# Table phase and attention phase of a language-model tower in one block, with the gathers issued in a row and the layer-norm statistics spread over six steps

## What was changed

The two phases share one `Block`, so there is no barrier between them; each engine waits for named semaphores of the table phase instead (`table_end`). The gathers move into GpSimd's part of the table phase: it waits for the table stores and issues all 16 in a row, with ten semaphores instead of five. The constants (biases, rotary table) are loaded in pass 11 of the table phase, and the constant tiles are set while it runs. In the last pass VectorE adds the bias of the last table row two instructions earlier. The rotary cosine product of element 0 moves from GpSimd to VectorE. Statistics: elements 0 to 6 ahead of the steps, element 7 at the end of step 0, and two elements at the end of each of steps 1 to 4; ScalarE's square roots come in five groups instead of four. Steps 0 to 5 and 14 and 15 are written out, and 6 to 13 are the loop. TensorE's instructions stay the same in number and order.

```diff
+GROUPS = (0, 1, 2, 4, 5, 6, 8, 10, 12, 14, 16)
...
-            token_table_phase(nc, **high, **shared)
-            attention_phase(nc, **high, **shared)
...
+            with nc.Block() as block:
+                token_table_phase(nc, block=block, **high, **shared)
+                attention_phase(nc, block=block, **high, **shared)
         feed_forward_phase(nc, **shared)
...
+                elif s == 11:
+                    load_constants()
...
-            sp.wait_ge(ids_in, 16)
-            for s in table_out:
-                sp.wait_ge(s, 16 * CB)
...
             for c in range(2, CB):
                 spread_embedding(c)
+
+            pool.wait_ge(ids_in, 16)
+            for s in table_out:
+                pool.wait_ge(s, 16 * CB)
+            pool.wait_ge(row_mm, RB * CB)
+            for i in range(len(gathered)):
+                for n in range(GROUPS[i], GROUPS[i + 1]):
+                    if n == 12:
+                        pool.wait_ge(q_sign_done, NT)
+                    nc.gpsimd.indirect_dma_start(
+                        out=h[:, n], out_offset=None, in_=table,
+                        in_offset=bass.IndirectOffsetOnAxis(ap=ids[:, n:n + 1], axis=0)).then_inc(gathered[i], 16)
...
                 row(c, j)
-                ternary(s)
-                row(c, j + 1)
-                if s + 1 < NT:
+                ternary_value(s)
+                if s == NT - 1:
+                    row(c, j + 1)
+                    ternary_out(s)
+                else:
+                    ternary_out(s)
+                    row(c, j + 1)
                     ternary_scale(s + 1)
...
+        FILL = NB // 2 - 2
+
+        def table_end(eng):
+
+            eng.wait_ge(row_done, 4 * CB)
+            eng.wait_ge(q_tr, 2 * CB)
+            eng.wait_ge(q_stored, 2 * CB)
+            eng.wait_ge(wqkv_lo_done, KD)
+            eng.wait_ge(wo_lo_done, 2)
...
-            gather(range(2, 3))
             pool.wait_ge(const_in, 16 * 5)
-            rotate_cos(0)
-            gather(range(3, len(gathered)))
-            pairs(pool, NB, step)
+            table_end(pool)
+            steps(pool, step)
...
             def step(n, b):
-                if isinstance(n, int) and n == 1:
-                    deviations(4, NB, 4)
+                if is_at(n, 1):
+                    deviations(4, 8, 4)
+                elif is_at(n, FILL - 1):
+                    deviations(8, NB, 5)
...
             def step(n, b):
                 maxima(n)
                 split_max(n)
-                if isinstance(n, int) and n < 2:
-                    statistics(4 + 8 * n, 8 + 8 * n)
-                    if n == 1:
-                        add_epsilon(4, NB)
                 if not is_last(n):
                     store_q(n + 1)
...
-                if is_first(n):
-                    statistics(8, 12)
                 if has_second(n):
                     split_x(n + 2)
+                if is_first(n):
+                    statistics(7, 8)
+                    add_epsilon(4, 8)
+                elif isinstance(n, int) and n < FILL - 1:
+                    statistics(6 + 2 * n, 8 + 2 * n)
+                    if n == FILL - 2:
+                        add_epsilon(8, NB)
...
+            table_end(dve)
+            statistics(0, 1)
+            add_epsilon(0, 1)
+            inverse_deviations(0, 1, 1)
+            dve.wait_ge(rstd_done, 1)
             norm(0)
-            split_x(0)
             statistics(1, 2)
             add_epsilon(1, 2)
+            split_x(0)
             inverse_deviations(1, 2, 2)
-            dve.wait_ge(rstd_done, 2)
-            norm(1)
+            statistics(2, 4)
+            add_epsilon(2, 4)
             dve.wait_ge(const_in, 16 * 5)
             store_kv(0, 0)
             turn_key(0)
-            statistics(2, 4)
-            add_epsilon(2, 4)
+            dve.wait_ge(rstd_done, 2)
+            norm(1)
+            inverse_deviations(2, 4, 3)
+            shift(2, 4, 3)
+            statistics(4, 5)
             store_q(0)
+            dve.wait_ge(q_out, 1)
+            nc.vector.tensor_tensor(heads(r_cos[:, 0:D]), heads(qk[:, 0:D]), angle(0, 0, D), ALU.mult).then_inc(cos_done, 1)
             rotate_sin(0)
             rotate_query(0)
             rotate_key(0)
             split_x(1)
-            inverse_deviations(2, 4, 3)
-            shift(2, 4, 3)
-            dve.wait_ge(consts, 1)
-            pairs(dve, NB, step)
+            statistics(5, 7)
+            dve.wait_ge(consts, 2)
+            steps(dve, step)
```

More of the change, by code:

```diff
@@ L32, in wait @@
     eng.wait_ge(sem, value)
[L35 to L43, removed]
 def lm_tower(nc, x_ids, emb, W1, b1, W2, b2, Wq, bq, Wk, bk, Wv, bv, Wo, bo, w_gu, w_proj, out):
@@ L76, in lm_tower @@
     ang = np.outer(np.arange(T, dtype=np.float32), freq.astype(np.float32)).astype(np.float32)
-    rope = np.stack([np.repeat(np.cos(ang), 2, 1), np.repeat(np.sin(ang), 2, 1) * np.tile([-1, 1], HD // 2)], 1)
-    rope_dram = nc.inline_tensor(rope.astype(np.float32), "rope_table").ap()
+    angles = np.stack([np.repeat(np.cos(ang), 2, 1), np.repeat(np.sin(ang), 2, 1) * np.tile([-1, 1], HD // 2)], 1)
+    rope_dram = nc.inline_tensor(angles.astype(np.float32), "rope_table").ap()
     with ExitStack() as ctx:
@@ L108, in lm_tower, with token_table_phase @@
                         wo_lo=split.enter_context(nc.sbuf_tensor("wo_lo", [P, REP, D], F32R)))
-            token_table_phase(nc, **high, **shared)
-            attention_phase(nc, **high, **shared)
+            low = lambda name, shape, dt=F32: split.enter_context(nc.sbuf_tensor(name, shape, dt))
+            signal = lambda name: split.enter_context(nc.semaphore(name))
+            high.update(bqkv=low("bqkv", [P, D + 2 * KV]), bo_bc=low("bo_bc", [P, D]), rope=low("rope", [P, 2, HD]),
+                        ones=low("ones", [P, T], BF16), den_ones=low("den_ones", [P, REP, HD]),
+                        spread=low("spread", [P, REP, NG, HD]), nm_s=low("nm_s", [P, REP, NG, HD], BF16),
+                        const_in=signal("const_in"), consts=signal("consts"),
+                        gathered=[signal(f"gathered{i}") for i in range(len(GROUPS) - 1)],
+                        row_done=signal("row_done"), q_tr=signal("q_tr"), q_stored=signal("q_stored"),
+                        wqkv_lo_done=signal("wqkv_lo_done"), wo_lo_done=signal("wo_lo_done"), signal=signal)
+            with nc.Block() as block:
+                token_table_phase(nc, block=block, **high, **shared)
+                attention_phase(nc, block=block, **high, **shared)
         feed_forward_phase(nc, **shared)
-def token_table_phase(nc, x_ids, ids, emb, W1, b1, W2, b2, w_gu, Wq, Wk, Wv, Wo, table, ident, identb, w_gu_t, h,
-                      wqkv_raw, wo_raw, wqkv_hi, wqkv_lo, wo_hi, wo_lo, mask_s, mask_t, T, V, E, CB, D, VC, KD, RB, H2, KV, HD, NG, REP, **_):
+def token_table_phase(nc, block, signal, x_ids, ids, emb, W1, b1, W2, b2, w_gu, Wq, Wk, Wv, Wo, table, ident, identb, w_gu_t, h,
+                      bq, bk, bv, bo, rope_dram, bqkv, bo_bc, rope, ones, den_ones, spread, nm_s, const_in, consts, gathered,
+                      row_done, q_tr, q_stored, wqkv_lo_done, wo_lo_done,
+                      wqkv_raw, wo_raw, wqkv_hi, wqkv_lo, wo_hi, wo_lo, mask_s, mask_t, NB, T, V, E, CB, D, VC, KD, RB, H2, KV, HD, NG, REP, **_):
     ROWG = 32
+    COPIES = HD // REP
     QW = 2 * D
@@ L125, in token_table_phase @@
         sb = lambda name, shape, dt=F32: ctx.enter_context(nc.sbuf_tensor(name, shape, dt))
-        sem = lambda name: ctx.enter_context(nc.semaphore(name))
+        sem = signal
         ps = lambda name, shape, dt=F32: ctx.enter_context(nc.psum_tensor(name, shape, dt))
@@ L164, in token_table_phase @@
         hid_done, gelu_done = sem("hid_done"), sem("gelu_done")
-        row_mm, row_done = sem("row_mm"), sem("row_done")
+        row_mm = sem("row_mm")
         table_out = [sem(f"table_out{i}") for i in range(4)]
@@ L171, in token_table_phase @@
             sem("q_diff_done"), sem("q_val_done"), sem("q_keep_done"), sem("q_kept_done"), sem("q_out_done"))
-        q_tr, q_stored = sem("q_tr"), sem("q_stored")
         wqkv_in, wo_in = sem("wqkv_in"), sem("wo_in")
@@ L181, in groups @@
             return t.rearrange("p (g w) -> p g w", w=GROUP)
-        block = ctx.enter_context(nc.Block())
         @block.sync
@@ L213, in load_ids, with load_constants @@
                     sp.dma_start(ids[:], x_ids.rearrange("b t -> t b").bitcast(U32)).then_inc(ids_in, 16)
+            def load_constants():
+                for w, c0, c1 in ((bq, 0, D), (bk, D, D + KV), (bv, D + KV, D + 2 * KV)):
+                    sp.dma_start(bqkv[:, c0:c1], w.partition_broadcast(P)).then_inc(const_in, 16)
+                sp.dma_start(bo_bc[:], bo.partition_broadcast(P)).then_inc(const_in, 16)
+                sp.dma_start(rope[:], rope_dram).then_inc(const_in, 16)
             def load_output_weights():
@@ L282, in _ @@
```

(63 more changed lines are left out.)

## The program it belongs to

```python
def reference(x, embed_table, W1, b1, W2, b2, Wq, bq, Wk, bk, Wv, bv, Wo, bo, w_gate_up, w_proj):
    # x: 16 x 128 ids; embed_table: 4096 x 16; W1: 8 x 16 x 512; W2: 8 x 512 x 512
    e, cb = embed_table[x], x // 512
    h = sum(where(cb == k, gelu(e @ W1[k] + b1[k]) @ W2[k] + b2[k], 0) for k in range(8))
    n = layernorm(h)                                  # (h - mean) / sqrt(var + 1e-5)
    q, k, v = n @ Wq + bq, n @ Wk + bk, n @ Wv + bv   # 16 query heads, 4 key-value heads, 32 wide
    q, k = rope(q), rope(k)                           # rounded to bf16
    h = h + (softmax(causal(q @ k.T)) * 512 ** -0.5 @ v) @ Wo + bo
    gate, up = split(layernorm(h) @ ternary(w_gate_up).T)
    return h + rms_norm(silu(gate) * up) @ ternary(w_proj).T
```

## Where the time went without the edit

| what | us |
|---|---|
| median of 3 runs | 770.59 |
| lowest, highest | 768.7, 773.84 |
| the profiled execution's own time | 773.72 |
| its span in the trace | 771.9 |
| TensorE busy, whole span | 715.1 (93%) |
| VectorE busy, whole span | 498.2 (65%) |
| TensorE busy between 120 and 160 us | 25.92 of 40, mean granted clock 0.85 |
| TensorE busy between 160 and 200 us | 27.25 of 40, mean granted clock 0.77 |
| TensorE busy between 220 and 240 us | 19.56 of 20, mean granted clock 1.00 |

### Profiler output for the unedited kernel

One profiled execution on the slowest core, in us unless ns is written; L12 is line 12 of the kernel. 1 busy time (PEld: TensorE's weight loads), 2 busy tenths in 40 slices (PEclk: granted clock), 3 DMA queues, 4 the chain that ended last, 5 costly groups with the idle time before them and its releaser, 6 DMA issues. The chain is left out here.

```text
span 771.9 us, 13535 instructions
## 1 busy us (share of the span) xinstructions
PE 715.1 (93%) x4643; PEld 389.3 (50%) x4653; DVE 498.2 (65%) x891; ACT 369.5 (48%) x532; POOL 152.2 (20%) x144
## 2 busy tenths in 40 slices
PE   8999999365899999999877999999999999999997
PEld 4444444153666766666554444444544445444443
DVE  1767778578678878787736888787235533554651
ACT  4576667313453443435235676675146621776320
POOL 4000000352112111121100333144003320233000
PEclk9999999877999999999979999999999999999999
DMA  8478875341000000000001111000000001000011
GB/s 257 158 216 271 242 212 185 131 114 52 1 1 0 1 0 0 0 0 0 1 1 55 56 55 55 1 1 0 28 28 0 0 14 42 0 0 0 1 55 54
DMA packets 25762, 44.15 MB, mean 57 GB/s; under 512 B 5216, under 2 KB 7040, under 8 KB 25728
## 3 DMA queue, kind: packets, MB, share of 16 engines
q1 hardware_dynamic: 24448, 39.52, 16.2%
q0 software_dynamic: 1280, 4.20, 1.8%
HBM read 31.12 MB, written 12.58 MB: 57 GB/s over the span
## 5 line engine op out<-in xcount | busy, mean ns | idle before, releaser
L445 PE MATMUL p_row<-h,act_t 128*128 128x512 f32 x256 | 116.2, 603 | 0.0
L1172 POOL TENSOR_TENSOR wqkv_raw<-wqkv_raw 128x512 f32<-128x512 f32 x56 | 76.1, 1358 | 124.4 <-ACT wqkv_raw L1236 124.4
L1484 PE MATMUL ps_gate<-x_hi,w_gu_t 128*128 128x512 f16 x256 | 97.0, 379 | 2.6 <-DVE x_lo L1267 2.6
L1484 PE MATMUL ps_up<-x_hi,w_gu_t 128*128 128x512 f16 x256 | 97.0, 379 | 0.0
L1484 PE MATMUL ps_up<-x_lo,w_gu_t 128*128 128x512 f16 x256 | 97.0, 379 | 0.0
L1484 PE MATMUL ps_gate<-x_lo,w_gu_t 128*128 128x512 f16 x256 | 97.0, 379 | 0.0
L1346 DVE TENSOR_TENSOR hid<-ps_up,wqkv_raw 128x512 f32<-128x512 f32 (+1 forms) x64 | 44.2, 690 | 69.4 <-PE ps_up L1484 35.0
L445 PEld LDWEIGHTS p_row<-h,act_t 128*128 128x128 f32 x256 | 47.5, 193 | 52.0 <-issue 52.0
L1236 ACT ACTIVATE wqkv_raw<-hid 128x512 f32<-128x512 f32 (+1 forms) x64 | 40.3, 629 | 42.2 <-DVE hid L1346 41.8
L652 ACT COPY scale<-ps_den 128x512 f32<-128x512 f32 x16 | 9.4, 587 | 92.4 <-PE ps_den L993 92.4
L1202 ACT CAST hn_hi<-hn_f 128x512 f32 (+1 forms) x64 | 39.3, 616 | 25.8 <-DVE hn_f L1274 22.1
(11 more groups left out here) (198 smaller groups left out, 1394.5 us busy)
## 6 DMA issues: line engine op xcount, KB each, us to landing
h<-in_L_ffn_w_gate_up_dram SPq DMA_DIRECT2D x16, 512.0 KB, 6.5
token_table<-h SPq DMA_DIRECT2D x32, 256.0 KB, 3.6
h<-in_L_tok_W_dram SPq DMA_DIRECT2D x7, 1024.0 KB, 8.2
qp_raw<-in_L_ffn_w_proj_dram SPq DMA_DIRECT2D x8, 512.0 KB, 3.5
out_dram<-wo_raw SPq DMA_DIRECT2D x16, 256.0 KB, 2.0
b_bc<-in_L_tok_b_dram SPq DMA_DIRECT2D x8, 256.0 KB, 6.2
h<-in_L_tok_W_dram SPq DMA_DIRECT2D x4, 256.0 KB, 3.7
wqkv_raw<-in_L_attn_Wq_dram SPq DMA_DIRECT2D x1, 1024.0 KB, 7.5
```

The lines of the kernel that those rows point to most:

```text
L445: last = nc.tensor.matmul(p_row[:, j % 2], act_t[:, c % 2, m, j * P:(j + 1) * P], w2[:, c % 2, m], start=(m == 0), stop=(m == KD - 1))
L1172: nc.gpsimd.tensor_tensor(acc, acc, sq[:, b], ALU.add).then_inc(acc_done, 1)
L1484: last = nc.tensor.matmul(bank[:, b], w_gu_t[:, k, bass.ds(col, P)], x[:, m % 2, k], start=(k == 0 and x is x2_hi), stop=(k == KD - 1 and ...
```

## On the chip

The edit saved 1.1% of the run time.

The changed kernel takes 762.63 us, median of 4 runs (760.94 to 763.42), against 770.68 us before (768.7 to 773.84). The ratio is 0.9889, 95% interval 0.9851 to 0.9927: faster by 1.1%. The profiled execution took 760.94 us with a span of 759.1 us, so the two traces lie 12.8 us apart, more than the medians do.

A forecast was written before the change was run, and what follows sets the result against it. TensorE was taken to bound the kernel, except from about 144 to 200 us, where it stands behind one chain from last table row to VectorE's early work. Gains 4 + 3 + 1 = 8 us: 770.6 to 762.5 us, range 757 to 768.5.

The forecast's parts named there:

- start of attention: From the last table row's bias add to the first statistics: these start near 149 us, 4 us earlier.
- step 0: First step of attention: fewer statistics before the query's bias add and an earlier cosine product, net 3 us gained.
- statistics ahead of its maxima: Two statistics now stand ahead of the first step's maxima on VectorE, a loss of 0.5 us.
- step 1: Second step of attention: 2.46 us leave its front, but TensorE's projection ends about then, so 1 us gained.
- TensorE's clock: A shorter stretch at the low clock, for which the prediction took nothing.
- the fifth group of square roots: A further group of square roots with its table switches on ScalarE, for which the prediction took nothing.
- The earlier bias add: End of the table phase: the last row's bias add moves ahead by about 1 us.
- The barrier: Between the last row's bias add and the first gather: the barrier goes, about 1 us gained.
- 2 us for the statistics: Four statistics, 2.46 us, stand ahead of the query's bias add; at most 2 us of that is on the path.
- 1.5 us for the gathers: With all gathers issued early, GpSimd's cosine product starts at once instead of at 177.28, worth 1.5 us.
- The spread statistics: Some 1.4 us a step go into VectorE's wait of 3.59 us before the residual, so they cost nothing.
- way to no gain: First gather lands no sooner, TensorE starts just as cold, table switches delay an exponential in step 5: about 769 us.

## Looking back

### Why the prediction was right in its total and partly wrong in its parts

The forecast was 762.5 us with a range of 757 to 768.5 us; measured are 762.63 us. It placed the whole gain between the end of the table phase and step 2, as 4 us at the start of attention, 3 us in step 0 (3.5 us less 0.5 us for statistics ahead of its maxima) and 1 us in step 1, and nothing after. These 8 us give 762.6 us. The places and the waits were right in the main. That the total is exact is luck: two effects that were taken as nothing, a gain of 1.45 us in TensorE's clock and a loss of 1.2 us by the fifth group of square roots, nearly cancel.

**The main cause.** The gain has three parts of like size. (1) The constants no longer load beside the first gather. Before, the gather's issue was followed by the first statistics after 6.34 us, afterwards after 3.65 us; with the loads put back beside it, it took 6.73 us and the kernel 766.16 us instead of 762.63 us. (2) All gathers are issued before GpSimd is needed for the rotary product. With the last eight held back, the stretch from step 0's maxima to step 1's took 16.50 us instead of 13.96 us and the kernel 766.21 us. (3) The statistics left the front of steps 0 and 1. Put back where they were, they cost 1.43 and 1.33 us there, and the kernel took 765.52 us. Each of these three kernels is still faster than the kernel before, so no one part is the whole gain. By the medians the three losses add up to 10 us, more than the 8.05 us of the change, as the parts overlap. Spreading the statistics alone, with all else as before, gave a ratio of 1.0005 (0.9970 to 1.0041): without part 2, VectorE has its hands free earlier only to wait for GpSimd. Parts 1 and 2 were not run alone.

**The start of attention, forecast 4 us up to the first statistics.** Measured 3.77 us, with two of its three terms off. The earlier bias add was taken at 1 us and gave 0.93 us. The constants were taken at 2 us and gave 2.69 us, and the kernel with only these loads put back shows that mechanism. The barrier was taken at 1 us, and this step was wrong: from the last bias add to the first gather it takes 4.25 us with the barrier and 4.10 us without. The gather must wait for the last store to land either way, and the barrier's own cost hid behind it to all but 0.15 us.

**From the first statistics to step 0's maxima, forecast a loss of 0.5 us.** The loss is 0.94 us (17.35 us instead of 16.41 us), and not by the step that was named. The two statistics that now stand ahead of the maxima cost 0.1 us at most: from the query's bias add to the maxima it takes 4.94 us with them and 4.84 us with the statistics put back. What the forecast missed is a load of ScalarE's square-root table. It stood right behind the barrier, over long before the gather landed; in the one block it came only when the first variance was there, at 147.03 us, the reciprocal waited 1.63 us instead of 0.27 us, and all up to the key's bias add came 1.37 us later. A gain of 0.57 us from the query's bias add to the maxima stands against that. It goes with the first cosine product on VectorE: that part takes 5.51 and 5.68 us in the two kernels that leave this product on GpSimd, and 4.84 to 4.95 us in the five others. That move was not run by itself. The Trainium skill, "ScalarE: Activation LUTs", section "What ACT_TABLE_LOAD costs", gives about 1283 ns for the load and 2.66 us for a whole switch with its drain. The trace agrees on the load, 1.28 us; the root started 0.01 us behind it, and with the load moved away the wait fell by 1.36 us, so here the measured cost is half of the page's total.

**Step 0 behind its maxima, forecast 3.5 us (2 us for the statistics, 1.5 us for the gathers).** Measured 3.36 us, by the two mechanisms named. The query's bias add comes 1.47 us sooner after the maxima, as the four statistics are gone. From there to the rotated query it takes 2.60 us instead of 4.02 us, so the cosine product that no longer stands behind the gathers is worth 1.42 us. The last 0.47 us had no term. It goes with the clock in the traces: TensorE waited 1.53 us instead of 3.38 us for VectorE, and its next four matmuls took 0.63 us instead of 1.09 us. With the eight gathers alone held back the loss was 2.54 us, as the cosine product then came later still after the query's bias add.

**Step 1, forecast 1 us.** The stretch became 2.78 us shorter. 1.33 us is the statistics, near the forecast. The other 1.45 us is what is left, and in the traces the clock goes with it: before the change TensorE waited 1.83 us for a reciprocal and was granted 0.50 just after, from 196 to 198 us, and afterwards it waited 0.22 us and was at 1.00 there. That term had been set to nothing. It isn't a sure effect of the change either, as the kernel with the statistics put back waited 1.73 us at the same place and stayed at 1.00.

**After step 1, forecast nothing.** The spread statistics do cost nothing on VectorE. The fifth group of square roots does: it adds a table load at 232.90 us for the roots and one at 243.43 us for the next exponential, and TensorE waits 1.03 us for that exponential at 246.72 us, as it does in no other step from 2 to 13. Steps 2 to 5 take 55.30 us with it and 54.13 us without, so the step that was costed at zero costs 1.2 us. The forecast had named this delay, in step 5, only in its way to no gain.

**The two profiles.** The 12.8 us between the two traces overstate the change by 5 us: 3.4 us at the very start, where the first matmuls took 2.09 us in one and 1.14 us in the other, and 1.8 us in the last steps of attention. Kernels with the same first instructions showed both forms. The Trainium skill, "TensorE: Matmul & The Clock Gate", section "What's actually happening", says that the number of slow matmuls at a kernel's start varies from run to run of one kernel. The traces here, one of each kernel, fit that as far as they go, but the granted clock was shown as 1.00 in both. Stretches between marks of the same instructions, with those left out, give 7.8 us, and the medians 8.05 us.

### What to carry to other kernels

When a barrier goes, ask what it kept apart and what stood behind it: here its own cost was 0.15 us, but the loads that it had pushed beside the first gather cost 2.7 us, and the table load that it had put early came onto the path. A wait that is taken away while TensorE is at its low clock may come back in part as slower matmuls: with that table load issued early, TensorE started 1.36 us sooner and the next maxima came 0.45 us sooner. Work moved off one engine pays only as far as the next producer is free: spread statistics by themselves gave no difference that could be told, and a gain once GpSimd's gathers were out of the way. Each further group that alternates between square roots and exponentials costs two table loads, and the one ahead of the exponentials lies on the path if another engine waits for them.

### What the runs showed of the hardware

- Two sine products of VectorE take 0.76 us by themselves and 1.84 us with one float32 product of GpSimd beside them, both reading SBUF; beside a bias add and a product they took 3.29 us. Statistics (0.69 us) ran at their usual length beside the gathers' issues.
- A gather of 128 rows of 2 KB was in use 3.65 us after its issue began, and 6.3 to 6.7 us with 672 KB of constants in flight on the other queue. Issues in a row follow each other every 1.25 us.
- A wait of TensorE of 1.8 us at the same place was followed by a granted clock of 0.50 in one trace and not in another, where it was 1.7 us. After the idle time ahead of attention the granted clock came back to 1.00 between 8.4 and 11.7 us after the first statistics, in kernels whose TensorE had the same instructions to run. The query's projection there, from the key's bias add to the query's, took 3.13 us with 2 of its 12 matmuls slow and 4.16 us with 8.
